# Fifteen short transfers of 32-byte parts on ScalarE's queue, four times in a streaming feature kernel

**Trace summary.** One profiled execution on the slowest core, in us unless ns is written; L12 is line 12 of the kernel. 1 busy time (PEld: TensorE's weight loads), 2 busy tenths in 40 slices (PEclk: granted clock), 3 DMA queues, 4 the chain that ended last, 5 costly groups with the idle time before them and its releaser, 6 DMA issues.

```text
span 117.4 us, 1570 instructions
## 1 busy us (share of the span) xinstructions
PE 93.7 (80%) x516; PEld 71.9 (61%) x516; DVE 77.1 (66%) x152; ACT 78.2 (67%) x67; POOL 4.7 (4%) x15
## 2 busy tenths in 40 slices
PE   0004995798888894999989697999999999999951
PEld 0003653575555583767558475676689899899940
DVE  1355062999999996563835698366658955497561
ACT  0433060959669592966959669696998888699900
POOL 1330700000000000000000000000000000000000
PEclk9999999689999999999999999999999999999999
DMA  3999999999999999999999999999999999999100
GB/s 66 420 399 419 416 438 413 436 436 419 436 419 436 436 419 422 419 430 430 436 430 419 424 436 436 430 394 427 422 419 424 413 419 422 414 407 358 43 0 10
DMA packets 5123, 44.85 MB, mean 382 GB/s; under 512 B 598, under 2 KB 987, under 8 KB 1915
## 3 DMA queue, kind: packets, MB, share of 16 engines
q1 hardware_dynamic: 4904, 44.57, 90.9%
q10 hardware_dynamic: 212, 0.19, 0.8%
HBM read 44.75 MB, written 0.00 MB: 381 GB/s over the span
## 4 chain that ended last, share of the span: by engine, by line
DMA 50%; PE 24%; DVE 16%; issue 5%; SPq 2%; ACT 0%; DVEq 0%; ACTq 0%
DMA x_ring<-x_main 50%; PE ft L282 11%; PE ft L283 10%; DVE x_unit L385 8%; DVE w_low L379 3%; DVE w_cut L375 1%; DVE w_high L378 1%; PE bc L293 1%; SPq L192 1%; DVE mixed L405 1%; PE bc L303 1%; SPq L191 1%; PE bc L307 1%; PE bc L310 1%; DVE by_them L402 1%
## 5 line engine op out<-in xcount | busy, mean ns | idle before, releaser
L257 ACT ACTIVATE low_copy<-x_ring 128x2048 uint8<-128x2048 uint16 (+7 forms) x33 | 74.9, 2269 | 29.1 <-DMA x_ring<-x_main 26.3
L282 PE MATMUL ft<-x_unit,w_high 128*128 128x512 f32 (+1 forms) x200 | 71.6, 374 | 9.4 <-DVE x_unit L385 9.1
L283 PE MATMUL ft<-x_unit,w_low 128*128 128x512 f32 (+1 forms) x200 | 68.3, 358 | 0.0
L385 DVE CAST x_unit<-x_ring 128x1024 fp32r<-128x1024 f32 (+3 forms) x84 | 51.7, 663 | 24.2 <-DMA x_ring<-x_main 17.7
L282 PEld LDWEIGHTS ft<-x_unit,w_high 128*128 128x128 f32 x200 | 39.1, 196 | 22.3 <-DVE x_unit L385 6.7
L283 PEld LDWEIGHTS ft<-x_unit,w_low 128*128 128x128 f32 x200 | 39.3, 197 | 4.5
L290 PE MATMUL ft<-xr_sb,small_sb 9*128 9x512 f32 (+1 forms) x10 | 2.1, 947 | 10.5 <-DMA xr_sb<-x_rem 10.5
L290 PEld LDWEIGHTS ft<-xr_sb,small_sb 9*128 9x128 f32 x10 | 1.2, 313 | 10.6 <-issue 10.4
L379 DVE TENSOR_TENSOR w_low<-w_sb,w_cut 128x512 fp32r<-128x512 f32 x10 | 6.8, 684 | 0.0
L375 DVE TENSOR_SCALAR w_cut<-w_sb 128x512 uint32<-128x512 uint32 x10 | 4.2, 421 | 3.5 <-DMA w_sb<-w_main 3.5
L257 ACT ACTIVATION_READ_ACCUMULATOR low_copy<-x_ring 128x1 f32 (+1 forms) x33 | 6.2, 187 | 0.0
(11 more groups left out here) (23 smaller groups left out, 12.5 us busy)
## 6 DMA issues: line engine op xcount, KB each, us to landing
x_ring<-x_main SPq DMA_DIRECT2D x13, 2048.0 KB, 21.2
x_ring<-x_last SPq DMA_DIRECT2D x7, 1024.0 KB, 18.5
x_ring<-x_main SPq DMA_DIRECT2D x4, 1024.0 KB, 16.7
w_sb<-w_main SPq DMA_DIRECT2D x1, 2048.0 KB, 11.6
x_ring<-x_last SPq DMA_DIRECT2D x1, 768.0 KB, 19.9
x_ring<-x_last SPq DMA_DIRECT2D x1, 640.0 KB, 20.0
w_sb<-w_main SPq DMA_DIRECT2D x1, 512.0 KB, 4.2
x_ring<-x_last SPq DMA_DIRECT2D x1, 512.0 KB, 20.9
```

Source lines behind the costliest of these rows:

```text
L257: nc.scalar.activation(low_copy[:, buf, 0:b - a], low, ACT.Copy, accum_out=place).then_inc(checked, 1)
L282: nc.tensor.matmul(bank, w_high[:, w0 + t], x[:, t], start=False, stop=False)
L283: mm = nc.tensor.matmul(bank, w_low[:, w0 + t], x[:, t], start=False, stop=stop and t == tiles - 1)
L385: nc.vector.tensor_copy(x_unit[:, buf, 0:b - a], x_ring[:, a:b]).then_inc(converted, 1)
```

**Starting point.**

| what | value |
|---|---|
| median time of the runs | 118.98 us |
| the profiled execution, its own time | 119.13 us |
| its span | 117.4 us |
| PE, DVE, ACT busy | 93.7, 77.1, 78.2 us |
| DMA queue of SyncE (q1) | 4904 packets, 44.57 MB, 90.9% of 16 engines' span |
| DMA queue of ScalarE (q10) | 212 packets, 0.19 MB, 0.8% of 16 engines' span |
| DMA x_ring<-x_main in the chain that ended last | 50% of the span |
| ACT, the checks at L257 | 74.9 us busy in 33, idle before them 29.1 us, of it 26.3 us for x_ring<-x_main |

**Task.**

```python
w = w_in @ W_ft + b_ft
b = b_in @ W_ft + b_ft
l0 = us * concat([w, b]) + them * concat([b, w])
l0 = clip(l0, 0, 1)
l1 = clip(l0 @ W1 + b1, 0, 1)
l2 = clip(l1 @ W2 + b2, 0, 1)
return l2 @ Wo + bo
```

**Modification.** A new input `names` and a tile `names_sb` are added. ScalarE issues fifteen transfers of 15, 14, ... 1 parts of 32 bytes each, into one partition, four times: behind the six checks of the first group, ahead of the third check of each of the two middle groups, and ahead of the fourth piece of the last group. From the second time on it first waits for the transfers of the time before, and at the end for all of them. Nothing reads what they bring.

```diff
--- before.py
+++ after.py
@@ -88,11 +88,13 @@
 
 WHOLE_PARTS = PARTS[:-2] + [(PART_CUTS[-3], PART_CUTS[-1])]
 CHECKS = len(FIRST) + (FULL - 1) * len(PARTS) + len(PIECES)
+
+NAMES, NAME = 15, 8
 W_CUTS = (0, 8, 40)
 W_FIRST = list(zip(W_CUTS, W_CUTS[1:]))
 
 
-def build(nc, x_main, x_last, x_rem, w_main, small, biases, sides, out):
+def build(nc, x_main, x_last, x_rem, w_main, small, biases, sides, names, out):
     with ExitStack() as ctx:
         def sb(name, shape, dt=F32):
             return ctx.enter_context(nc.sbuf_tensor(name, shape, dt))
@@ -118,6 +120,7 @@
         ones_col = sb("ones_col", [P, 1])
         ones_row = sb("ones_row", [1, GR // Q])
         redo = sb("redo", [1, 1], I32)
+        names_sb = sb("names_sb", [1, NAMES * (NAMES + 1) // 2, NAME])
         sides_sb = sb("sides_sb", [1, 2 * ROWS])
         ut = sb("ut", [P, 2, ROWS])
         by_us = sb("by_us", [P, GC])
@@ -154,6 +157,7 @@
         sides_landed = sem("sides_landed")
         small_landed = sem("small_landed")
         ones_set = sem("ones_set")
+        names_landed = sem("names_landed")
         biases_landed = sem("biases_landed")
         blocks_cleared = sem("blocks_cleared")
         blocks_set = sem("blocks_set")
@@ -256,22 +260,36 @@
                 low = x_ring[:, a:b].bitcast(U16)[:, 0::2]
                 nc.scalar.activation(low_copy[:, buf, 0:b - a], low, ACT.Copy, accum_out=place).then_inc(checked, 1)
 
+            def bring_names(times):
+
+                if times is not None:
+                    act.wait_ge(names_landed, 16 * NAMES * times)
+                for n in range(NAMES, 0, -1):
+                    at = n * (n - 1) // 2
+                    act.dma_start(names_sb[:, at:at + n], names[:, 0:n, 0:NAME]).then_inc(names_landed, 16)
+
             for k, (a, b) in enumerate(FIRST):
                 act.wait_ge(first_landed[k], 16)
                 if k >= 2:
                     act.wait_ge(checked, k - 1)
                 sum_low(k % 2, GC * a, GC * b, low_sums[:, k:k + 1])
+            bring_names(None)
             with act.Fori(1, FULL) as r:
                 for c, (a, b) in enumerate(PARTS):
                     i = len(PARTS) * (r - 1) + len(FIRST) + c
                     act.wait_ge(x_landed[c], 16 * r)
+                    if c == 2:
+                        bring_names(r)
                     act.wait_ge(checked, i - 1)
                     sum_low(c % 2, GC * a, GC * b, low_sums[:, bass.ds(i, 1)])
             for k, (a, b) in enumerate(PIECES):
                 i = CHECKS - len(PIECES) + k
                 act.wait_ge(piece_landed[k], 16)
+                if k == 3:
+                    bring_names(FULL)
                 act.wait_ge(checked, i - 1)
                 sum_low(k % 2, HC * a, HC * b, low_sums[:, i:i + 1])
+            act.wait_ge(names_landed, 16 * NAMES * (FULL + 1))
 
         @block.tensor
         def _(pe):
@@ -520,6 +538,7 @@
         "small": small,
         "biases": np.concatenate(biases).reshape(1, -1),
         "sides": np.stack([np.asarray(r_us), np.asarray(r_them)]).reshape(1, 2 * ROWS),
+        "names": np.tile(np.arange(NAMES + 1, dtype=np.float32)[:, None], (1, 2 * NAME)).reshape(1, NAMES + 1, 2 * NAME),
     }
     arrays = {name: np.ascontiguousarray(a) for name, a in arrays.items()}
     nc = bacc.Bacc("TRN2", target_bir_lowering=False, num_devices=1)
```

**Forecast.** The input stream was taken as the bound, ScalarE not far behind. Lateness of 2.8 us plus the fourth burst's 5.4 us, less waiting and 1.8 us slack, moves the end 3.5 to 5.4 us: 123.2 us, 120.2 to 128.0 us.

**Outcome.** The kernel now needs 13.5% more time.

The change made the kernel 13% slower: 135.17 us (median, 135.12 to 135.21) against 118.98 us, a ratio of 1.1346 with an interval of 1.1309 to 1.1383. The span grew from 117.4 to 133.4 us, by 16.0 us.

A forecast was written before the change was run, and what follows sets the result against it.

The forecast's parts named there:

- ScalarE's lateness in its checks: At the end of ScalarE's checks: the last check ends 7.2 us later, or 5.3 us if issues run beside a check.
- 0.36 us for an issue: On ScalarE, each of the sixty added issues: 0.36 us, so 5.4 us for a burst (4.4 to 7.3 us).
- The upper bound that was given, 0.49 us: ScalarE's price of an issue, from four issues that took 1.94 us together; behind the 7.3 us bound for a burst.
- what earlier bursts leave: ScalarE before the fourth burst: waits give back some 2.6 us of the third burst's 5.4 us, leaving 2.8 us.
- The waits behind the fourth burst: ScalarE's last checks: only about 1 us of waiting stands behind the fourth burst's 5.4 us.
- The slack of the last clip against the checks: Final clip at 113.72 us, after the reduction and the total: about 1.8 us of slack against the checks.
- Issues do run beside a check that is under way: Last group on ScalarE: if issues run beside one check of 1.91 us, the last check ends 5.3 us later.
- Their own time: DMA transfers: 480 small packets of 71 ns add about 2.1 us spread over 16 engines, mostly hidden behind ScalarE's lateness.
- the refills are early enough for a small delay: Ring refills are issued some 20 us before they land, so a 5 us delay should not empty the queue.
- A risk that was right for another place: Small packets falling on few DMA engines would hold up every part of the stream and raise the time further; no size.

The follow-up runs named there:

- the kernel of three forms: Against the changed kernel, sixty ScalarE transfers at the same four places: thirty of 1 part, fifteen of 16 parts, fifteen over eight partitions; 120.78 us, one run.

**Why the prediction was wrong: the direction held, the price of an issue was half of the real one.**

The forecast was 123.2 us, 120.2 to 128.0 us, slower by ScalarE's lateness in its checks; the kernel took 135.17 us, 16.2 us more than the 118.98 us of before.

**The main cause.** ScalarE issues sixty transfers of a dear form, 0.73 us each and 11 us a burst, and its checks stand behind them; the end waits for the last check. With the same sixty transfers, packets and bytes on the same queue, but each part in a partition of its own, an issue took 0.32 us and the kernel 120.87 us; with the same parts in four transfers it took 121.00 us. So about 14 of the 16.2 us are the price of the issues on ScalarE, with what that price brings on in its later checks, and not the transfers.

**The step that failed: 0.36 us for an issue.** It was taken from the kernel's own small transfers: four that fill eight partitions each took 1.94 us together, and one of 1 KB 0.29 us. The mean of sixty was meant to lie between these, but the new ones have another form, several separate parts into one partition. Their issues took 0.43 us for 1 part and 0.59 to 0.91 us for 2 to 15 parts, median 0.73 us. The stream is not the reason: in a kernel with other forms at the same four places fifteen transfers of eight partitions took 0.32 us each and those of 1 part 0.27 us, amid the stream. The upper bound that was given, 0.49 us, was a bound of one form only.

**The step that followed from it: what earlier bursts leave.** The sum let the first two bursts be paid back and kept 2.8 us of the third. With 11 us a burst only a part is paid back, as ScalarE waited only about 1.2 us for each full part before: the check behind the second burst began 17.3 us late (68.26 instead of 51.00 us), and the one just ahead of the third burst's place was still 12.3 us late (82.86 instead of 70.59 us) before that burst held anything up. The check ahead of the fourth burst was 12.9 us late (105.61 instead of 92.72 us), where 2.8 us had been forecast. (The waits behind the fourth burst, put at about 1 us, add up to 1.4 us in the kernel before; that slip is small.)

**A wait that was left out.** Each burst but the first waits for the one before it to land. The transfers were taken to have landed by then. In the trace the second burst waited until 56.84 us, 10.9 us after the last issue of the first began, and so did not run beside the check that began at 50.31 us. Without that wait the kernel took 131.50 us: the wait is worth 3.7 us. The dear issues are not its reason: with 0.32 us an issue the first burst was out 5.7 us earlier, at 40.62 us, and the second still waited until 55.67 us. The trace points to the stream beside it: in its records of single packets the last small packets of the first burst stand about 0.6 us apart, as long as one 16 KB packet of the stream took (0.61 us). The 14.3 us of the dear form and the 3.7 us of this wait overlap, as together they exceed the 16.2 us.

**What held.** The slack of the last clip against the checks was forecast as 1.8 us; the last check ended 17.85 us later and the span 16.0 us later, which leaves 1.85 us. Issues do run beside a check that is under way: five of the first fifteen began in its time. The transfers hid on ScalarE's own queue: with one burst landed and most of the second issued a part of the stream was converted at 65.80 us, before at 65.71 us. Their own time had even been put too high, at 480 packets of 71 ns, a mean that the queue's larger packets had set: in the packet records it is 960, with the completions, of 9 ns each in the median, 0.5 us spread over 16 engines instead of 2.1 us. And the refills are early enough for a small delay; they are not for 17 us, when the queue ran dry near 72 us, though that held ScalarE up by 0.1 us at most.

**A risk that was right for another place.** The forecast had said that the small packets might fall on few DMA engines and hold up every part of the stream. Put on the stream's own queue, the same transfers do slow the stream, by 2.0 to 2.1 us a burst: with SyncE as issuer the kernel took 127.64 us, and four of ScalarE's checks waited 2.55 to 3.46 us for their part instead of 0.47 to 1.36 us. The Trainium skill, in "DMA: Bandwidth & Descriptors", section "Queues, rings and completion order", says that SyncE and ScalarE own one ring each on the same DMA engines, that each engine takes descriptors in ring order and goes round between the rings. The traces are in line with it: in ScalarE's queue small packets and stream packets seem to have taken turns, by those 0.6 us, and the stream's parts were not late; in the stream's own queue the parts behind a burst were 2.0 to 2.1 us late. In that queue the 32-byte packets of a burst spread over 0.9 us the first time and 8.6 us the fourth, so some engines were held up more than others; which ones the records do not say. Why a burst costs 2 us there stays open: even 30 packets of 9 ns on one engine, one part and one completion of each transfer, would be 0.3 us (an estimate from the packet records).

The Trainium skill, in "DMA: Bandwidth & Descriptors", section "Issuing engines are not separate DMA queues", says that the sequencer's time to start a transfer is usually small beside the transfer. For one transfer the trace agrees: an issue took 0.73 us, and the first burst landed 10.9 us after its last issue began. The sixty starts together still held ScalarE for 44 us, which is where most of the loss came from.

**What stays open.** Why parts in one partition cost about twice as much as the same parts over partitions was not taken apart further; the length of the list is not the reason (120 parts in one transfer 0.83 us, 15 parts 0.87 us), nor is a change of length between issues (fifteen of 8 parts 0.63 us each, 132.43 us). The kernel that put the parts over partitions also gave its transfers a pattern of two dimensions (`names[0, 0:n, 0:NAME]`) instead of three (`names[:, 0:n, 0:NAME]`), and the two were not separated. That kernel stays 1.8 us slower than the one before, which took 119.11 us beside it: its last check ended at 115.26 us, 3.8 us later than the 111.42 us of before, of which the slack of 1.85 us hides about half. ScalarE stood idle for 11.9 us there ahead of the check behind its second burst, about half of it until 55.67 us, for the landing of the first; a kernel with both the cheap form and no such wait was not tried.

**What to carry to other kernels.**

Price a transfer's issue by a row of the same form, and count the issues against the engine that makes them: here sixty transfers of 15 KB in all cost 16 us, where four transfers of the same parts cost 2 us. An engine that does work on which buffers or the end wait, with only a fourth of its time to spare, should issue few transfers, or ones over partitions; moving them to the engine whose queue carries the stream took back only 7.5 of the 16.2 us. Look also at what the issue loop itself waits for, as a landing beside a full queue was 11 us away here with dear issues and 15 us with cheap ones.

**What the runs showed of the hardware.**

- An issue's duration goes by the form of the transfer, amid the stream too, and SyncE took as long for it (0.71 us) as ScalarE (0.73 us): 1 part of 32 bytes 0.27 us among its like, eight partitions 0.32 us, 1 to 15 partitions 0.32 us in the median; 8 parts into one partition 0.63 us, 16 parts 0.61 us, 15 parts 0.87 to 0.91 us, 120 parts 0.83 us.
- ScalarE's queue got 960 packets more for 480 parts in sixty transfers (1172 against 212), and 540 more for 480 parts in four transfers (752). The Trainium skill, in "DMA: Bandwidth & Descriptors", section "Why a DMA increments its semaphore by 16 and not by 1", says that a transfer issued by SyncE or ScalarE runs on as many DMA engines, up to 16, as divide its slowest dimension, with one completion on each. By that rule, a transfer of n parts has n packets of data and n completions, 240 a burst, and one of 120 parts has 120 and 15; the counts agree (4 x 240 = 960, 4 x 135 = 540), and so does the kernel of three forms (780 more: 15 x 32, 30 x 2 and 15 x 16).
- The same small transfers cost a saturated stream nothing that the landings show when they stood in ScalarE's queue (65.80 against 65.71 us), and 2.0 to 2.1 us for each fifteen in the stream's own queue.
- A burst in ScalarE's queue landed late beside the stream however fast it was issued: the next burst could start at 56.84 us with issues of 0.73 us, and at 55.67 us with issues of 0.32 us.
